# Context products against a folded output weight in a fused decoder layer

## The chip, the core and the metric

The kernel runs on one core of a Trainium2 chip. The core has TensorE for matrix products (PE in the profile, its weight loads are PEld), VectorE (DVE), ScalarE (ACT), GpSimd (POOL) and SyncE (SP), which here only issues transfers. Each runs its own instruction list in order, and they meet at semaphores. The metric is the device time of one launch in microseconds.

## The reference

A decoder layer in float32 with three blocks, each followed by a residual sum and a layer norm without weights, over 16 independent items of 256 tokens and 128 channels:

```python
x = _layernorm(x + _L0_attn_ref(x, ...))            # selective state space block
x = _layernorm(x + _L0_xattn_ref(x, ctx_768, ...))  # 8 heads over a shared context
x = _layernorm(x + _L0_ffn_ref(x, ...))             # 8 experts, the best 2 of a token count
```

The first block projects to 256 channels and a gate, convolves four taps, derives a step `dt` and rows B and C (16 states each), runs `h = exp(dt*A)*h + dt*u*B` along the tokens for 16 states of 256 channels, and sums `h*C` over the states. The second block attends with 8 heads of 128 to 1024 context rows of 96 channels, the same rows for all items. The third weighs `square(relu(x @ w1)) @ w2` of eight experts by routing weights.

## The kernel before

Items go through a software pipeline. `run_pipeline` calls `iteration(i)` on each engine for i from -3 to 17, the middle ones in a hardware loop. In one iteration an engine serves several items at once: the front of item `jf = i+2` (projections, convolution, step), the scans of `js = i+1`, the heads of item i, routing and experts of `jx = i-1`, the last norm of `jo = i-2`. An iteration has eight slots h, one for each head, and the order of work within a slot is written out by hand for each engine. LAG = 2 shifts the heads: in slot h the scores are those of `g = 8*i + h - 2`, and the row maxima those of `g + 3`.

**Heads.** The query side is folded with the key weight (`wqk`), so a head's query has 96 channels. Two heads form a pair of 512 columns. For a pair's score tile of 128 keys (eight tiles a pair) `scores` makes three products in a reduced float32 form (L412 to L414) into one of two banks `st`, and ScalarE takes the exponential into `p_t` (L675). The row maximum that is subtracted comes from two products per 128 queries (`row_gaps` L435, `row_sums` L445), an absolute value on ScalarE (L714) and one VectorE reduction (`row_max` L987); `rows` (L495) transposes the maxima. `weigh` (L422) multiplies a tile of exponentials with the context itself, extended by a column of ones:

```python
m = mm(gb[0:CD + 1, :], ctx_1[:, kt, :], p_t[:, kt, :, :].rearrange("p a q -> p (a q)"), start=kt == 0, stop=kt == KT - 1)
```

The context is the operand that stays, 512 columns of exponentials move. After eight tiles ScalarE copies `gb` to `g_t` (L774), and for each head `weigh_values` (L515) multiplies `g_t` with `wvo`, the folded value and output weight, into bank `mb`, which the front of other items uses too. VectorE takes the reciprocal of the denominator (L1096) and accumulates into `acc` (L1103, two instructions a head).

**Scans.** GpSimd makes `db = dtu * B` (`drive`, L859), ScalarE the decay `da`, VectorE the scan, its product with C and the sum (`scan` L965, `read_out` L973, `add_state` L979). SCANS lists which states go in which slot: slots 0 to 7 have 1, 2, 3, 3, 1, 2, 1 and 3 scans. After the last one VectorE gates the sum to `y` (L1071), TensorE projects it (L576), VectorE adds the residual (L1079). `b_all` and `c_all` hold all 16 rows of an item, each broadcast over 128 partitions by SyncE's loads out of a scratch tensor in memory.

**Norm, routing, experts.** The second norm of `jx` has its statistics in slot 3 and its result in slot 4; routing (L1058 to L1123) is in slot 5; the four pairs of experts (`expert_hidden`, `expert_outs` L476) lie in slots 5, 6, 7 and 0 (EXPERT_SLOTS).

Ahead of iteration -1 `fold` builds the folded weights, once.

Of the kernel before, what the change touches and what calls it, by code (L numbers as in the profile page):

```python
# [38 lines left out]
EXPERT_SLOTS = (5, 6, 7, 0)  # L39
# [7 lines left out]
def valid_head(g):  # L47
    return not isinstance(g, int) or 0 <= g < B * HEADS

# [20 lines left out]
def experts_at(i, h):  # L70

    return (i - 1, h - EXPERT_SLOTS[0]) if h else (i - 2, PAIRS - 1)

# [18 lines left out]
def decoder(nc, d, out):  # L92
    with ExitStack() as ctx:
# [18 lines left out]
        def outs_bank(j):  # L112
# [23 lines left out]
        ctx_1 = sb("ctx_1", [128, KT, CD + 1])  # L136
# [3 lines left out]
        wvo = sb("wvo", [CD + 1, HEADS, H + 1])  # L140
# [29 lines left out]
        b_all = sb("b_all", [128, N, L])  # L170
        c_all = sb("c_all", [128, N, L])
# [25 lines left out]
        g_t = sb("g_t", [CD + 1, 2, L])  # L197
        rden = sb("rden", [128, QT])
# [19 lines left out]
        relu = sb("relu", [128, 2, L])  # L218
        hid = sb("hid", [128, 2, L])
# [11 lines left out]
        wvo_zeroed = sem("wvo_zeroed")  # L231
# [71 lines left out]
        g_full = sem("g_full")  # L303
        g_t_ready = sem("g_t_ready")
        z_full = sem("z_full")
        rden_ready = sem("rden_ready")
        acc_added = sem("acc_added")
# [15 lines left out]
            (wv_t[:, :, :], d["wv_t"]), (wo[:, :, :], d["wo"]), (out_w[:, :, :], d["out_w"]), (ctx_1[:, :, 0:CD], d["ctx"]),  # L323
# [5 lines left out]
        CONSTS = 7  # L329
# [6 lines left out]
        def _(sp):  # L336
# [6 lines left out]

            def iteration(i):
                jn, jf, js, jo = i + 3, i + 2, i + 1, i - 2
                if valid(jf):
                    for c in range(4):
                        if due(past := 32 * jf):
                            sp.wait_ge(bc_loaded[c], past)
# [8 lines left out]
                if valid(jf):  # L358

# [3 lines left out]
                    for c in range(4):  # L363
                        s = slice(4 * c, 4 * c + 4)

                        if due(jf):
                            sp.wait_ge(hc_ready, N * (jf - 1) + 4 * c + 4)
                        sp.dma_start(b_all[:, s, :], bc_dram[s, :].partition_broadcast(128)).then_inc(bc_loaded[c], 16)
# [10 lines left out]
        def _(pe):  # L379
# [36 lines left out]
            def weigh(g, h, c, pairs):  # L416
# [6 lines left out]
                if kt == KT - 1:  # L423
                    m.then_inc(g_full, 1)
# [798 lines left out]
```

## Time and profile before

| what | value |
|---|---|
| median of three runs | 1483.93 us (1480.01 to 1484.29) |
| the profiled execution, its own time | 1483.57 us |
| its span in the profile | 1481.7 us |
| busy share TensorE, VectorE, ScalarE, GpSimd | 90%, 87%, 70%, 41% |
| mean granted TensorE clock | 0.948 of full speed |
| transfers | 79.08 MB, 53 GB/s over the span |

The busy time of TensorE counts modelled ends of pipelined matmuls. A float32 product appears as two matmul instructions, each with its own weight load. The chain of waits follows the work that ended last back from its end, and so shows what a piece took when others waited for it.

### The profile page before, as it was taken

What the parts mean: (1) busy time and instruction counts of PE and PEld (TensorE: products, weight loads), DVE (VectorE), ACT (ScalarE), POOL (GpSimd) and SP (SyncE); (2) the same over time, 40 slices, a digit from 0 to 9 for tenths busy, and PEclk for the clock granted to TensorE, in tenths of its full rate; (3) what the DMA queues carried; (4) which work ended last, traced back from release to release, by engine and by line L of the source; (5) the groups of instructions that cost most, each with busy time, mean ns of one, the idle gap of its engine ahead of it and who ended that gap; (6) DMA issues with size and microseconds to landing.
All of it is one profiled execution on the core that took longest, in us unless ns stands there. A gap on an engine that the chain in (4) does not pass through costs nothing.

```text
span 1481.7 us, 23254 instructions
## 1 busy us (share of the span) xinstructions
PE 1328.5 (90%) x5696; PEld 873.8 (59%) x5696; DVE 1284.5 (87%) x2990; ACT 1032.0 (70%) x2330; POOL 604.3 (41%) x517
## 2 busy tenths in 40 slices
PE   4137999999999999999999999999999999989996
PEld 3024656666575666666565666656566666657664
DVE  4989899999999999999999999999999999986333
ACT  4436777777877777686877777687777767765652
POOL 3644435344543444344444434345353524441000
PEclk9556999999999999999999999999999999999997
DMA  7030303021211203021210302021110302100000
GB/s 244 8 118 24 99 4 119 4 87 40 87 40 32 89 4 118 7 86 39 86 35 4 120 4 95 29 86 39 55 66 4 121 1 87 36 4 1 5 0 8
DMA packets 33875, 79.08 MB, mean 53 GB/s; under 512 B 4864, under 2 KB 16448, under 8 KB 33824
## 3 DMA queue, kind: packets, MB, share of 16 engines
q1 hardware_dynamic: 33376, 78.29, 16.1%
q8 instruction: 21, 0.34, 0.1%
q10 hardware_dynamic: 448, 0.20, 0.1%
q14 instruction: 30, 0.25, 0.1%
HBM read 75.86 MB, written 2.62 MB: 53 GB/s over the span
## 4 chain that ended last, share of the span: by engine, by line
PE 49%; DVE 27%; issue 10%; ACT 4%; DVEq 1%; ACTq 0%
PE gb L422 17%; DVE state L965 13%; DVE state L973 5%; PE st L412 5%; PE st L413 5%; PE st L414 5%; PE fb L476 3%; PE gaps L435 3%; PE sums L445 3%; DVE ysum L979 3%; PE mb L515 3%; DVE acc L1153 2%; PE mb L576 1%; DVE acc L1103 1%; PE fb L461 1%
## 5 line engine op out<-in xcount | busy, mean ns | idle before, releaser
L422 PE MATMUL gb<-p_t,ctx 128*97 128x512 f32 x1024 | 539.8, 609 | 0.0
L675 ACT ACTIVATE p_t<-st 128x512 f32<-128x512 f32 x512 | 305.0, 596 | 188.4 <-PE st L414 186.8
L965 DVE TENSOR_TENSOR_SCAN state<-da,db 128x512 f32<-128x512 f32 x256 | 396.8, 1550 | 13.1 <-POOL db L859 4.1
L412 PE MATMUL st<-q_hi,key_hi 97*128 97x512 f32 x512 | 368.2, 719 | 0.0
L873 POOL TENSOR_TENSOR q_lo<-q_all,q_hi 96x256 fp32r<-96x256 f32 x128 | 100.3, 784 | 606.6 <-ACT q_all L757 591.9
L859 POOL TENSOR_TENSOR db<-dtu,b_all 128x512 f32<-128x512 f32 x256 | 340.7, 1348 | 8.4 <-DVE state L965 8.3
L684 ACT ACTIVATE da<-dt,a_neg 128x256 f32<-128x256 f32 (+1 forms) x512 | 228.7, 505 | 18.1 <-POOL dt L901 12.6
L987 DVE CUSTOM_DVE_ANT_0 larger<-sums,w 128x512 f32<-128x512 f32 x256 | 175.8, 687 | 47.6 <-PE sums L445 41.7
L413 PE MATMUL st<-q_lo,key_hi 97*128 97x512 f32 x512 | 204.6, 400 | 0.0
L414 PE MATMUL st<-q_hi,key_lo 97*128 97x512 f32 x512 | 203.4, 397 | 0.0
L714 ACT ACTIVATE w<-gaps 128x512 f32<-128x512 f32 x256 | 154.1, 602 | 65.7 <-PE gaps L435 64.2
L973 DVE TENSOR_TENSOR state<-state,c_all 128x512 f32<-128x512 f32 x256 | 178.0, 695 | 16.1 <-DVE state L965 0.5
L979 DVE TENSOR_TENSOR ysum<-ysum,state 128x512 f32<-128x512 f32 x256 | 175.7, 686 | 9.0
L422 PEld LDWEIGHTS gb<-p_t,ctx 128*97 128x97 f32 x1024 | 152.1, 168 | 34.8 <-ACT p_t L675 7.7
L445 PE MATMUL sums<-key_sum,q_hi 96*128 96x512 f32 x256 | 138.3, 540 | 37.9 <-DVE mx L987 37.8
L412 PEld LDWEIGHTS st<-q_hi,key_hi 97*128 97x128 f32 x512 | 99.2, 194 | 108.5 <-issue 82.5
L413 PEld LDWEIGHTS st<-q_lo,key_hi 97*128 97x128 f32 x512 | 99.8, 195 | 97.6 <-issue 94.7
L435 PE MATMUL gaps<-key_gap,q_hi 96*128 96x512 f32 x256 | 113.0, 441 | 18.5 <-ACT q_all L757 15.8
L414 PEld LDWEIGHTS st<-q_hi,key_lo 97*128 97x128 f32 x512 | 97.5, 191 | 22.8
L445 PEld LDWEIGHTS sums<-key_sum,q_hi 96*128 96x128 f32 x256 | 49.3, 193 | 97.5 <-DVE mx L987 87.6
L435 PEld LDWEIGHTS gaps<-key_gap,q_hi 96*128 96x128 f32 x256 | 48.8, 191 | 62.8 <-ACT q_hi L754 32.7
L1103 DVE SCALAR_TENSOR_TENSOR acc<-mb,rden,acc 128x128 f32<-128x128 f32 x256 | 78.1, 347 | 7.8 <-POOL acc L878 2.9
(147 smaller groups left out, 2005.0 us busy)
## 6 DMA issues: line engine op xcount, KB each, us to landing
b_all<-bc_rows SPq DMA_DIRECT2D x64, 512.0 KB, 3.9
c_all<-bc_rows SPq DMA_DIRECT2D x64, 512.0 KB, 5.9
x_t<-in_x_t SPq DMA_DIRECT2D x16, 128.0 KB, 2.1
x_tok<-in_x SPq DMA_DIRECT2D x16, 128.0 KB, 2.1
out<-out_tok SPq DMA_DIRECT2D x16, 128.0 KB, 4.7
w<-in_w SPq DMA_DIRECT2D x2, 512.0 KB, 6.9
p_t<-in_wq_t SPq DMA_DIRECT2D x1, 512.0 KB, 6.1
p_t<-in_wo SPq DMA_DIRECT2D x1, 512.0 KB, 7.4
```

The lines of the kernel that those rows point to most:

```text
L412: mm(st[c % 2][:, :], key_hi[:, ks], hi, start=True, stop=False)
L413: mm(st[c % 2][:, :], key_hi[:, ks], lo, start=False, stop=False)
L414: mm(st[c % 2][:, :], key_lo[:, ks], hi, start=False, stop=True).then_inc(st_full, 1)
L422: m = mm(gb[0:CD + 1, :], ctx_1[:, kt, :], p_t[:, kt, :, :].rearrange("p a q -> p (a q)"), start=kt == 0, stop=kt == KT - 1)
L435: mm(gaps[:, :], q_hi[0:CD, h, 128 * qt:128 * qt + 128], key_gap[:, :], start=True, stop=True).then_inc(gaps_full, 1)
L445: mm(sums[:, :], q_hi[0:CD, h, 128 * qt:128 * qt + 128], key_sum[:, :], start=True, stop=True).then_inc(sums_full, 1)
L675: fn(p_t[:, CH * (h % 2) + c, :, :], st[c % 2][:, :].rearrange("p (a q) -> p a q", a=2), ACT.Exp).then_inc(p_ready, 1)
L684: m = fn(da[:, n % RING, ct, t], dt[:, ct, t], ACT.Exp, scale=a_neg[:, ct, n:n + 1])
L859: tt(db[:, n % RING], dtu[:, :, :], b_all[:, n:n + 1, :].to_broadcast([128, CT, L]), ALU.mult).then_inc(db_ready, 1)
L965: v.tensor_tensor_scan(state[:, :], da[:, n % RING].rearrange("p c t -> p (c t)"), db[:, n % RING].rearrange("p c t -> p (c t)"), 0.0, ALU ...
L973: v.tensor_tensor(states, states, c_all[:, n:n + 1, :].to_broadcast([128, CT, L]), ALU.mult).then_inc(hc_ready, 1)
L979: v.tensor_tensor(ysum[:, :, :], ysum[:, :, :], state[:, :].rearrange("p (c t) -> p c t", c=CT), ALU.add).then_inc(ysum_done, 1)
```

## The change

`weigh` no longer multiplies exponentials with the context. A new array `vals` holds, for each of the eight key tiles and each head, the context times that head's folded weight (128 channels), 32 KB in each partition. It is made once, in iteration -1, by 16 products on TensorE (`first_values`) that ScalarE copies (`keep_values`), and it takes the place of `ctx_1`, `g_t` and the long-lived `wvo`. The exponentials of one head and 128 queries are now the operand that stays, and 128 columns of `vals` move, four products a tile, into the four quarters of `gb`. `weigh_values` is gone, and VectorE reads the pair out of `gb` once, in the even slots.

The last channel of the folded weight is subtracted from all channels (`shifted_weights`, which leaves the following norm as it was), and the free last column of `vals` is one, so that the denominator comes out in column 127.

`b_all` and `c_all` hold 8 of the 16 rows; row n lies at n % 8, and its load waits until row n - 8 was read out. SyncE's loads are four separate points of an iteration. The second norm, routing and experts move one slot forward (slots 2 and 3, 4, and 4 to 7), the last norm to slots 0 and 1, and the order within the slots changes on all engines.

```diff
-EXPERT_SLOTS = (5, 6, 7, 0)
+EXPERT_SLOTS = (4, 5, 6, 7)
+HALF = N // 2
...
+def value_parts(h):
+    return range(2 * KT * h // FIRST, 2 * KT * (h + 1) // FIRST)
...
-        b_all = sb("b_all", [128, N, L])
-        c_all = sb("c_all", [128, N, L])
+        b_all = sb("b_all", [128, HALF, L])
+        c_all = sb("c_all", [128, HALF, L])
...
+            def rows_loaded(j, c):
+                s, k = slice(4 * c, 4 * c + 4), slice(4 * c % HALF, 4 * c % HALF + 4)
+                if due(past := N * j + 4 * c + 4 - HALF):
+                    sp.wait_ge(hc_ready, past)
+                sp.dma_start(b_all[:, k, :], bc_dram[s, :].partition_broadcast(128)).then_inc(bc_loaded[c], 16)
+                sp.dma_start(c_all[:, k, :], bc_dram[N + 4 * c:N + 4 * c + 4, :].partition_broadcast(128)) \
+                    .then_inc(bc_loaded[c], 16)
...
                 if valid(js):
+                    rows_loaded(js, 2)
...
+                if valid(jo):
+                    sp.wait_ge(normed[2], QT * (jo + 1))
+                    sp.dma_start(out_dram[jo], out_tok[:, :, :]).then_inc(out_stored, 16)
+                if valid(js):
+                    rows_loaded(js, 3)
                 if valid(jf):
...
                     sp.wait_ge(bc_stored, 16 * (jf + 1))
...
+                    for c in range(2):
+                        rows_loaded(jf, c)
...
+            def first_values(k):
+                kt, half = k // 2, k % 2
+                if k >= 2:
+                    pe.wait_ge(vals_set, k - 1)
+                mm(st[half][:, :], ctx_t[:, 128 * kt:128 * kt + 128], wvo[:, 4 * half:4 * half + 4, :].rearrange("p h c -> p (h c)"),
+                   start=True, stop=True).then_inc(vals_full, 1)
...
                 if kt == 0:
                     if due(pairs):
-                        pe.wait_ge(g_t_ready, pairs)
-                m = mm(gb[0:CD + 1, :], ctx_1[:, kt, :], p_t[:, kt, :, :].rearrange("p a q -> p (a q)"), start=kt == 0, stop=kt == KT - 1)
+                        pe.wait_ge(acc_added, pairs)
+                    if isinstance(g, int) and g == 0:
+                        pe.wait_ge(vals_set, 2 * KT)
+                for a in range(2):
+                    for qt in range(QT):
+                        k = H * (QT * a + qt)
+                        m = mm(gb[:, k:k + H], p_t[:, kt, a, 128 * qt:128 * qt + 128], vals[:, kt, 2 * (h // 2) + a, :],
+                               start=kt == 0 and k == 0, stop=kt == KT - 1, skip_group_check=True)
                 if kt == KT - 1:
-                    m.then_inc(g_full, 1)
+                    m.then_inc(z_full, 1)
...
-            def weigh_values(i, g, h, hd, pairs):
...
-                for qt in range(QT):
-                    m = mm(mb[:, (H + 1) * qt:(H + 1) * qt + H + 1], g_t[:, ph % 2, 128 * qt:128 * qt + 128],
-                           wvo[:, ph, :], start=True, stop=True)
-                m.then_inc(z_full, 1)
...
-                    if valid_head(g - 1) and hd % 2 == 0:
-                        act.wait_ge(g_full, pairs)
-                        fn(g_t[:, :, :], gb[0:CD + 1, :].rearrange("p (a q) -> p a q", a=2), ACT.Copy).then_inc(g_t_ready, 1)
...
+            def shifted_weights():
+                dve.wait_ge(others_loaded, OTHERS)
+                dve.wait_ge(consts_set, CONSTS)
+                v.tensor_tensor(vals[:, 0, :, 0:H - 1], wo[:, :, 0:H - 1], wo[:, :, H - 1:H].to_broadcast([128, HEADS, H - 1]), ALU.subtract) \
+                    .then_inc(wo_shifted, 1)
...
+                    if valid_head(g - 2) and h % 2 == 0:
+                        dve.wait_ge(z_full, pairs)
+                        z = gb[:, :].rearrange("p (a q c) -> p a q c", a=2, q=QT)
+                        v.reciprocal(rden[:, :, :], z[:, :, :, H - 1]).then_inc(rden_ready, 1)
+                        dve.wait_ge(rden_ready, pairs)
...
+                        for qt in range(QT):
+                            v.scalar_tensor_tensor(acc[:, qt, 0:H - 1], z[:, 0, qt, 0:H - 1], rden[:, 0, qt:qt + 1],
+                                                   acc[:, qt, 0:H - 1], ALU.mult, ALU.add).then_inc(acc_half, 1)
+                        dve.wait_ge(acc_half, QT * pairs)
+                        for qt in range(QT):
+                            m = v.scalar_tensor_tensor(acc[:, qt, 0:H - 1], z[:, 1, qt, 0:H - 1], rden[:, 1, qt:qt + 1],
+                                                       acc[:, qt, 0:H - 1], ALU.mult, ALU.add)
+                        m.then_inc(acc_added, 1)
```

The order within a slot h after the change, where it matters (before: the accumulations of a head stood behind the first row maximum, `drive` behind `q_lo`, the residual one scan behind `y`):

- TensorE: queries, score tiles 0 and 1, `rows`, context tiles 2 and 3 of the head before, the experts' first product, the first gaps and sums, score tile 2, second gaps, score tile 3, context tile 0, second sums, the experts' second product, context tile 1.
- VectorE: routing (slot 4), the normalised `x2` (slot 3), first scan, `y` (slot 6), first read-out, the pair out of `gb` (even slots), first sum, first row maximum, second scan, second read-out, residual (slot 6), second sum, third scan, second row maximum, third read-out, experts, third sum.
- GpSimd: first `drive`, the start of `acc` (slot 4), `low_x2` (slot 3), second `drive`, `q_lo`, third `drive`.

## Rows read from the trace of the kernel before

**Rows 1.** The page's totals: busy us, share of the span, instructions.

```profile
span 1481.7 us, 23254 instructions
PE 1328.5 (90%) x5696; PEld 873.8 (59%) x5696; DVE 1284.5 (87%) x2990; ACT 1032.0 (70%) x2330; POOL 604.3 (41%) x517
```

**Rows 2.** Stretches: length; PE, PEld, DVE, ACT, POOL busy; granted clock; DMA share, GB/s.

```profile
60.00:92.60 32.60, 5.24 (x10) 2.53 (x10) 30.20 (x36) 14.24 (x32) 13.52 (x10) 0.50 0.25 98
92.60:168.50 75.90, 58.79 (x184) 36.11 (x185) 68.88 (x120) 45.95 (x103) 36.49 (x31) 0.70 0.18 60
672.70:757.50 84.80, 81.33 (x356) 53.60 (x355) 79.13 (x186) 63.52 (x146) 37.17 (x33) 0.98 0.17 54
842.40:925.60 83.20, 79.83 (x356) 52.65 (x355) 78.06 (x187) 63.55 (x146) 37.69 (x33) 1.00 0.16 55
1347.50:1481.70 134.20, 120.02 (x548) 82.62 (x546) 51.33 (x211) 65.08 (x140) 8.74 (x12) 0.94 0.01 4
```

**Rows 3.** The gated output's line: durations min/median/max in ns, first and last start.

```profile
L1071 DVE TENSOR_TENSOR y<-ysum,gate x16: 691/818/1760, 92.6 to 1347.5; 128x512 f32<-128x512 f32 x16
```

**Rows 4.** The chain of waits within one iteration: start us, us, what.

```profile
674.87 0.23 PE st L412
...
675.79 0.45 PE mb L515 x4
676.24 0.86 PE gb L422 x2
...
677.44 0.91 PE fb L476 x8
```

**Rows 5.** Groups of weight loads: busy us, mean ns; idle before.

```profile
L422 PEld LDWEIGHTS gb<-p_t,ctx 128*97 128x97 f32 x1024 | 152.1, 168 | 34.8 <-ACT p_t L675 7.7 <-issue 3.7
L515 PEld LDWEIGHTS mb<-wvo,g_t 97*128 97x128 f32 x512 | 74.6, 190 | 9.8 <-ACT g_t L774 1.5 <-issue 1.2
```

**Rows 6.** Timeline of the experts' second product: its eight weight loads, merged.

```profile
328.55 0.97 PEld L476 LDWEIGHTS fb<-w,hid 128*128 128x128 f32 x8 [0.74 <-ACT hid L705]
```

**Rows 7.** Timeline of VectorE, one head's accumulation.

```profile
676.80 0.17 DVE L1096 RECIPROCAL rden<-mb 128x2 f32<-128x2 f32 x1
677.01 0.61 DVE L1103 SCALAR_TENSOR_TENSOR acc<-mb,rden,acc 128x128 f32<-128x128 f32 x2
```

**Rows 8.** Waits in one iteration (673 to 758): us in total, times, longest.

```profile
DVE res L1079 <- PE mb L576: 1.4, 1, 1.4
...
DVE larger L987 <- PE sums L445: 0.5, 1, 0.5
```

**Rows 9.** Scan and read-out groups, the shortest scan, one beside GpSimd's products.

```profile
L965 DVE TENSOR_TENSOR_SCAN state<-da,db 128x512 f32<-128x512 f32 x256 | 396.8, 1550 | 13.1 <-POOL db L859 4.1
L965 DVE TENSOR_TENSOR_SCAN state<-da,db x256: 1218/1232/3649, 32.5 to 1343.2; 128x512 f32<-128x512 f32 x128
L973 DVE TENSOR_TENSOR state<-state,c_all 128x512 f32<-128x512 f32 x256 | 178.0, 695 | 16.1 <-DVE state L965 0.5
...
687.61 2.55 DVE L965 TENSOR_TENSOR_SCAN state<-da,db 128x512 f32<-128x512 f32 x1
685.30 3.77 POOL L859 TENSOR_TENSOR db<-dtu,b_all 128x512 f32<-128x512 f32 x3
```

**Rows 10.** The tail: output steps after 1347.5 us, and the timeline behind the last tile.

```profile
L515 PE MATMUL mb<-wvo,g_t x56: 271/275/378, 1351.2 to 1456.9; 97*128 97x129 f32 x56
1454.10 0.60 ACT L774 ACTIVATE g_t<-gb 97x512 f32<-97x512 f32 x1 [1.19 <-PE gb L422]
1458.03 0.49 DVE L992 BATCH_NORM_STATS2 stats<-acc 128x6 f32<-128x128 f32 x2
```

**Rows 11.** Timeline of the start: VectorE's low weight parts, TensorE's wait for `u`.

```profile
47.66 1.65 DVE L952 TENSOR_TENSOR wqk_lo<-wqk,wqk_hi 128x768 fp32r<-128x768 f32 x1
65.08 2.02 PE L613 MATMUL mb<-u,xp_w 128*96 128x256 f32 x4 [21.27 <-POOL u L910]
```

**Rows 12.** Transfers by issue: count, KB each, median us to landing.

```profile
c_all<-bc_rows SPq DMA_DIRECT2D x64, 512.0 KB, 5.9
```

More of the change, by code:

```diff
@@ L389, in fold @@
                         m.then_inc(fold_full, 1)
+                pe.wait_ge(wo_shifted, 1)
                 for h in range(HEADS):
                     half = (sums, gaps)[h // 4]
-                    m = mm(half[0:CD, 128 * (h % 4):128 * (h % 4) + 128], wv_t[:, h, :], wo[:, h, :], start=True, stop=True)
+                    m = mm(half[0:CD, 128 * (h % 4):128 * (h % 4) + 128], wv_t[:, h, :], vals[:, 0, h, :], start=True, stop=True)
                     if h % 4 == 3:
@@ L610, in iteration @@
                             pe.wait_ge(front_loaded, FRONT)
-                        values_read(g - 1)
                         for ct in range(CT):
                             m = mm(mb[0:G3, 0:L], xp_w[:, ct, :], u[:, ct, :], start=ct == 0, stop=ct == CT - 1)
+                        m.then_inc(mb_full, 1)
+                    if valid_head(g + LEAD) and h == HEADS - 1:
+                        row_sums(g + LEAD, nh, 1)
+                    if valid_head(g):
+                        scores(g, hd, 3)
+                    if valid_head(g):
+                        weigh(g, hd, 0, pairs)
+                    if valid_head(g + LEAD) and h < HEADS - 1:
+                        row_sums(g + LEAD, nh, 1)
+                    if valid(jf) and h == 3:
+                        pe.wait_ge(xn_ready, jf + 1)
+                        pe.wait_ge(mb_drained, front_base(jf) + 4)
+                        for ct in range(CT):
+                            m = mm(mb[:, L * ct:L * ct + L], dt_w[:, 128 * ct:128 * ct + 128], xn[0:R, :], start=True, stop=True)
                         m.then_inc(mb_full, 1)
@@ L668, in fold, with keep_values @@
                     act.wait_ge(fold_full, f + 3)
-                    fn(wvo[0:CD, 4 * f:4 * f + 4, 0:H], (sums, gaps)[f][0:CD, :].rearrange("p (h c) -> p h c", h=4),
+                    fn(wvo[:, 4 * f:4 * f + 4, :], (sums, gaps)[f][0:CD, :].rearrange("p (h c) -> p h c", h=4),
                        ACT.Copy).then_inc(fold_set, 1)
                 fn(w1_hi[:, :], w1[:, :], ACT.Copy).then_inc(w1_hi_set, 1)
+            def keep_values(k):
+                kt, half = k // 2, k % 2
+                act.wait_ge(vals_full, k + 1)
+                fn(vals[:, kt, 4 * half:4 * half + 4, 0:H - 1], st[half][:, :].rearrange("p (h c) -> p h c", h=4)[:, :, 0:H - 1],
+                   ACT.Copy).then_inc(vals_set, 1)
             def exp_scores(g, h, c):
@@ new lines, in iteration @@
+                    if valid_head(g):
+                        exp_scores(g, hd, 0)
+                    if valid(jf) and h == 2:
+                        act.wait_ge(sg_log_ready, jf + 1)
+                        fn(sg[:, :, :], sg[:, :, :], ACT.Exp).then_inc(sg_ready, 1)
+                    if valid_head(g + 2):
+                        act.wait_ge(row_full, g + 3)
+                        fn(q_hi[CD:CD + 1, h, :], sums[CD:CD + 1, 0:L], ACT.Copy).then_inc(row_ready, 1)
+                    if valid_head(g + LEAD):
+                        act.wait_ge(q_full, g + LEAD + 1)
+                        fn(q_hi[0:CD, nh, :], gaps[0:CD, 0:L], ACT.Copy).then_inc(q_hi_ready, 1)
+                        if due(past := g + LEAD - 1):
+                            act.wait_ge(q_lo_ready, past)
+                        fn(q_all[:, nh % 2, :], gaps[0:CD, 0:L], ACT.Copy).then_inc(q_all_ready, 1)
@@ new lines, in iteration @@
+                    add_part(0)
+                    if valid_head(g + LEAD):
+                        row_max(g + LEAD, 0)
+                    scan_part(1)
+                    if valid(jo) and h == 1:
+                        if due(past := 16 * jo):
+                            dve.wait_ge(out_stored, past)
+                        normalise(2, jo, out_tok, acc2)
+                    if valid(jx) and h == 2:
+                        dve.wait_ge(acc_added, pairs)
+                        moments(1, jx, acc)
```

468 lines of the change are left out of this document (195 added, 273 removed).

## The prediction

> **What bounds the kernel now.** I began with the totals [rows 1]: TensorE is covered for 90% of the span, so it looks like the bound, but matmul ends are modelled, and VectorE stands close behind. The second view is the busy time by stretch [rows 2]. Before the first gated output `y` at 92.6 us TensorE is nearly idle and VectorE full; between two `y` of the middle (84.8 and 83.2 us) VectorE is busy 79.1 and 78.1 us and TensorE 81.3 and 79.8; after the last `y` VectorE is down to 51 of 134 us and TensorE has 120. There are 15 such intervals from 92.6 to 1347.5 us [rows 3]: the first is 75.9 us [rows 2], the other 14 average (1254.9 - 75.9)/14 = 84.2 us. So the span is about 93 us of start, 75.9 + 14 x 84.2 of steady work and 134 us of tail, and each is costed by itself.
>
> In the steady part both engines matter. The chain of waits [rows 4] gives what a matmul takes when it is the next in line, which the modelled durations hide: 0.86 us for a context tile (two instructions), 0.45 us for one head's output step, 0.91 us for eight 128x128 ones. One iteration on TensorE by these prices: 32 tiles x 0.86 = 27.5 us and 8 x 0.45 = 3.6 us for the two steps that the change touches. VectorE's idle 5.7 us of an iteration holds few real waits: 1.4 us for the output projection ahead of the residual, 0.5 us for a row sum [rows 8]; the rest is gaps of a tenth between instructions. VectorE therefore can give back only its own work and about 2.5 us of waits; it is the floor, whatever TensorE saves.
>
> **Part 1, context times folded weight.** Removed on TensorE: 1024 context instructions (32 tiles an iteration) and 8 output steps, 3.6 us. Added: each tile is four 128x128 products in float32, eight instructions, each with its own load of the exponentials. The nearest row is the experts' second product, of exactly this shape: eight weight loads in a row take 0.97 us, of which the last counts 0.19 to its own end, so they follow each other at (0.97 - 0.19)/7 = 0.111 us, and eight cost 0.89 us [rows 6]; the chain says 0.91 [rows 4]. So a tile goes from 0.86 to 0.89 (bounds 0.86, if loads vanish wholly behind the columns, and 0.91): 32 x 0.03 = +1.0 us (0 to 1.6), and TensorE's net is -3.6 + 1.0 = -2.6 us an iteration.
>
> Here a summed view speaks against the change: the recorded load time is 873.8 us now [rows 1]; without 152.1 and 74.6 [rows 5] and with 4096 loads of 0.19 us (778) it is 1425 us, nearly the span. If these loads could not overlap each other, a tile would cost 8 x 0.19 = 1.52 us. Rows 6 show them overlapping, since eight times 0.19 is 1.52 and they took 0.97, and so I keep 0.89. The Trainium skill, page Trainium Perfetto Trace Analysis, section Identifying the Most-Contended Engine, says to judge TensorE's headroom by summed LDWEIGHTS time over the window, which would call the new kernel 96% full of loads; by it the sum would be that of the load rival below, and the trace at this shape does not agree.
>
> On ScalarE the copy of `gb` to `g_t` goes (64 x 0.6 us); ScalarE is busy 63.5 of 84.8 us [rows 2], so this is worth nothing by itself. On VectorE a head now costs one reciprocal and two accumulations, 0.20 us from the reciprocal's start to the first and 0.61 for the pair [rows 7]; afterwards two heads share one reciprocal: 4 x 0.20 = -0.8 us an iteration. The accumulations stay (127 columns for 128), and the second wait, between the halves, stands where the second head's reciprocal wait stood.
>
> New is a handover: the products land in `gb` and VectorE reads them there, so the next pair's first tile waits for `acc_added` where it waited for a 0.6 us copy. Queued behind it on TensorE are the second row sums, the experts' outputs and the next slot's queries; VectorE's row maximum waits for those sums. VectorE needs 0.20 + 2 x 0.61 + gaps, about 1.6 us; between a pair's last tile and the next pair's first TensorE has nine score or row products of 0.23 us [rows 4], 2.1 us. So it fits if VectorE stands ready. In the other direction: the last tile follows the row transposes, which wait for the second row maximum of the slot before; two tiles later (1.9 us) the pair's output is there, while VectorE does a scan (1.22), a read-out (0.7) [rows 9] and, in all but one of the four even slots, experts' or routing work first. I charge 0.2 us to each of four even slots, 0.8 us (bounds 0 and 2 us a slot).
>
> **Part 2, the new order.** The residual's wait of 1.4 us [rows 8] should go: `y` is followed by read-out, two accumulations, a row maximum and a scan, over 5 us, where one scan stood. The other 1.1 us of VectorE waits go as TensorE gets 2.6 us of slack. Against that stands `drive` 12 on GpSimd, now behind `low_x2`, which waits for the normalised `x2` of the same slot; its scan is the third of slot 3, some 8 us into the slot, so I charge 0.3 us (0 to 1.5). Routing and experts go from slots 5, 6, 7, 0 to 4 to 7: slot 4, which has one scan, gets what slot 5, with two scans and the step, had; this evens VectorE's slots and is how the 1.1 us is to be had. Sum of VectorE: -0.8 - 1.4 - 1.1 + 0.8 + 0.3 = -2.2 us, less than TensorE's 2.6, so VectorE decides: 14 x -2.2 = -31 us; the first interval I leave alone.
>
> What I can't price is the meeting of scans and GpSimd. A scan takes 1.22 us alone; the mean is 1.55 [rows 9], so 256 x 0.33 = 84 us of the span are scans made longer, as at 687.61 (2.55 us) while GpSimd ran three products from 685.30. The change moves `q_lo` behind the second product of a slot, so products start at other times. I take no change, and as bounds half of the 84 either way, 42 us. The Trainium skill, page SBUF — State Buffer, section Who interferes with whom, says that the later of two such instructions blocks wholly; row 687.61 agrees.
>
> **Part 3, half the B and C rows.** Costed at nothing. The bursts of eight loads become four pairs; the last to land takes 5.9 us [rows 12]. Rows 8 to 11 go out when row 3 was read, at the end of slot 7, and are used in slot 2; rows 12 to 15 after row 7 in slot 2, ahead of use in slot 3; the two of the next item after slots 3 and 5 for slots 6 and 7. The nearest cover is one slot, 10 us, against 6 us. The queue's order (x_tok, x_t, the output's store, then rows 12 to 15) holds waits that slots 0 and 1 meet. Were it late, GpSimd and then the scan would wait, up to 6 us an iteration.
>
> **Part 4, start and tail.** VectorE is back to back from 47.66 to 92 us, and one subtraction of 1016 columns is put at its head: 1.65 us for 768 columns [rows 11], so 2.2. The second half of the fold waits for it, ScalarE behind it until about 53 us; the decays queued there are needed only after the convolution. Sixteen products for `vals` (32 x 0.86 us at the granted half clock, 27 us) go to TensorE where it is busy 5.2 of 32.6 us [rows 2] and waits 21 us for `u` [rows 11]; ScalarE's 16 copies lie in its idle time. I take +3 us (2 to 8).
>
> The tail is TensorE's. 56 instructions of output steps [rows 10] are 14 x 0.45 = 6.3 us, of which the last two lie in the closing chain; 12 x 0.45 - 48 tiles x 0.03 = -4.0 us. After the last tile came the copy at 1454.10, two output steps and accumulations, and statistics at 1458.03 [rows 10]: 3.9 us, for which 1.6 us now stand: -2.3. Together -6.3 us.
>
> Sum: 1481.7 - 31 + 3 - 6.3 = 1447.4 us of span; the profiled run took 1483.57, 1.9 more than its span and 0.4 under the median of 1483.93. So 1449 us.
>
> **Rivals.** *No gain* (0.13): what TensorE saves becomes TensorE waits, since VectorE has 0.8 us less work and gets new waits of 2.5. Steady part 0, start and tail -3: about 1480 us. For it speaks VectorE at 93 to 94%. *Slower by the handover* (0.13): VectorE reaches `gb` ahead of TensorE in the even slots and stands there. The gain is gone at 34/(4 x 14) = 0.6 us more per even slot; at 1 us it is 56 - 34, so 1506 us. Against it: TensorE is the one with slack. *Loads bind* (0.03): 512 tiles x (1.52 - 0.89) = +320 us, about 1770 us. *Scans freed* (0.14): 42 us more, 1407 us. The forecast itself (1432 to 1466) has 0.52, and 0.05 lies between it and no gain.
>
> **How the numbers follow.** Between 1408 and 1489 lie most of the freed scans, the forecast, the gap and no gain, about 0.82; the handover and the loads stay out. Faster by over 0.3% (under 1479.5; 0.3% is about what can be told from no change): 0.14 + 0.52 + 0.05 + 0.04 of no gain = 0.75; within 0.3%: 0.09; slower: 0.16.
>
> **What would show it.** The new context product at 0.111 us spacing; 8288 matmuls; `y` to `y` near 82 us; VectorE busy near 78 us of it and its wait at the residual gone; few waits at the reciprocal; TensorE now idle for several us, waiting on `acc_added` or row maxima; the last tile to the statistics in 1.6 us; first `y` near 95.6 us. Wrong would make it: mean scans far from 1.55 us, reciprocals waiting over 0.6 us in the even slots, or scans waiting for `db`.

## The result and the profile after

The kernel after takes 1553.44 us (median of four runs, 1551.41 to 1554.46), the kernel before 1483.37 beside it: 1.0475 times as long, 95% interval 1.0455 to 1.0495. Forecast were 1449 us, within 1408 to 1489, with 0.75 for faster.

First the page's totals and clock line of the kernel after, to be laid beside [rows 1]; the last line is the clock line of the kernel before. Each digit there is the granted TensorE clock in a fortieth of the span, in tenths of full speed (9 is 90% or more).

```profile
span 1550.3 us, 28031 instructions
PE 1364.6 (88%) x8288; PEld 1164.1 (75%) x8288; DVE 1324.0 (85%) x2925; ACT 1015.4 (65%) x2282; POOL 618.7 (40%) x517
PEclk9656999999997999999799999989999999989998
PEclk9556999999999999999999999999999999999997
```

VectorE has 65 instructions fewer than before and is busy 39.5 us more. Both large engines have a smaller share of a longer span: each waits more. The stretches show where. Below are three intervals from one `y` to the next, and the tail; columns as in [rows 2].

```profile
797.30:884.70 87.40, 79.91 (x516) 69.44 (x515) 81.33 (x184) 62.25 (x141) 38.38 (x32) 0.96 0.16 54
884.70:974.20 89.50, 82.04 (x516) 71.42 (x515) 81.98 (x184) 62.23 (x141) 38.38 (x32) 0.94 0.15 52
974.20:1066.90 92.70, 85.88 (x516) 74.66 (x516) 82.04 (x184) 62.24 (x142) 38.34 (x32) 0.89 0.16 50
1419.50:1550.20 130.70, 116.14 (x781) 103.42 (x779) 48.99 (x201) 60.82 (x133) 8.64 (x12) 0.94 0.01 4
```

VectorE is busy 81 to 82 us in an interval, where it was 78 to 79 [rows 2], and the granted clock has gone from 0.98 and 1.00 to 0.89 to 0.96. The first `y` starts at 98.0 us (92.6 before, [rows 3]) and the last at 1419.5:

```profile
L1081 DVE TENSOR_TENSOR y<-ysum,gate x16: 680/681/1502, 98.0 to 1419.5; 128x512 f32<-128x512 f32 x16
```

So the 68.6 us of longer span are +5.4 at the start, +66.6 in the fifteen intervals (1321.5 against 1254.9), and -3.4 in the tail (130.8 against 134.2). The steady part lost, and there the scans come first. Below are the groups of the scan and the context tile after (busy us, mean ns, idle before), and the scan's own line (min/median/max ns), beside [rows 9]:

```profile
L974 DVE TENSOR_TENSOR_SCAN state<-da,db 128x512 f32<-128x512 f32 x256 | 447.4, 1748 | 14.9 <-POOL db L863 4.1
L452 PE MATMUL gb<-vals,p_t 128*128 128x128 f32 x4096 | 569.7, 290 | 56.1 <-DVE acc L1109 56.1
```

```profile
L974 DVE TENSOR_TENSOR_SCAN state<-da,db x256: 1198/1234/3694, 32.7 to 1415.0; 128x512 f32<-128x512 f32 x128
```

The median scan is what it was, 1.23 us; the mean went from 1.55 to 1.75 us and the sum from 396.8 to 447.4, +50.6 us, because 41 scans take over 2.8 us where 4 did. The tile's line has what is new: TensorE stands 56.1 us ahead of the context tile, waiting for VectorE's accumulation. The list of waits (us in total, times, longest) has the same wait and its counterparts; the last three lines are those of the kernel before.

```profile
DVE rden L1098 <- PE gb L452: 58.9, 39, 8.8
PE gb L452 <- DVE acc L1109: 56.1, 16, 4.2
DVE larger L996 <- PE sums L476: 47.0, 22, 5.0
DVE res L1127 <- PE mb L603: 2.2, 1, 2.2
...
DVE rden L1096 <- PE mb L515: 20.5, 13, 5.3
DVE larger L987 <- PE sums L445: 41.7, 19, 5.5
DVE res L1079 <- PE mb L576: 23.8, 16, 2.3
```

Most of the waits at the row sums and at the reciprocal lay in the tail before. In the last 14 intervals the row sums cost VectorE 2.0 us an iteration for 0.5, and the reciprocal 2.2 for 0.1 (worked out from the two traces).

One interval shows how the long scans and the stand at `gb` hang together. First comes a context tile in its chain of waits, then the timeline around slots 7 and 0 (start us, length us, what; in brackets the idle time before and what ended it):

```profile
802.73 0.89 PE gb L452 x8
```

```profile
814.78 3.68 DVE L974 TENSOR_TENSOR_SCAN state<-da,db 128x512 f32<-128x512 f32 x1
814.85 2.52 POOL L863 TENSOR_TENSOR db<-dtu,b_all 128x512 f32<-128x512 f32 x2
...
820.68 0.73 POOL L905 TENSOR_TENSOR q_lo<-q_all,q_hi 96x256 fp32r<-96x256 f32 x1 [3.31 <-ACT q_all L782]
821.37 2.53 POOL L863 TENSOR_TENSOR db<-dtu,b_all 128x512 f32<-128x512 f32 x2
821.47 3.53 DVE L974 TENSOR_TENSOR_SCAN state<-da,db 128x512 f32<-128x512 f32 x1
...
826.19 0.17 DVE L1098 RECIPROCAL rden<-gb 128x4 f32<-128x4 f32 x1
827.13 0.61 DVE L1109 SCALAR_TENSOR_TENSOR acc<-gb,rden,acc 128x127 f32<-128x127 f32 x2
827.80 2.07 PE L452 MATMUL gb<-vals,p_t 128*128 128x128 f32 x8 [4.24 <-DVE acc L1109]
```

The tile is as forecast, 0.89 us. At 820.68 GpSimd's `q_lo`, held by ScalarE's `q_all`, lets go, and the last drive of slot 7 and the first of slot 0 run back to back. The scan that began within 0.1 us of them takes 3.53 us. Behind it on VectorE stand the last norm's statistics, a read-out, and only then the pair in `gb`. TensorE, whose next instruction is the following pair's first tile, stands 4.24 us, and the tile behind the stand takes 2.07 us for the 1.05 of others in this timeline. The stretches around the stand, columns as above:

```profile
818.00:823.50 5.50, 5.50 (x33) 4.26 (x31) 5.43 (x11) 3.02 (x8) 2.82 (x3) 1.00 0.50 149
823.60:827.80 4.20, 0.00 (x1) 0.00 (x1) 3.99 (x13) 3.44 (x9) 0.30 (x1) 0.69 0.34 109
827.80:831.40 3.60, 3.60 (x16) 3.50 (x17) 3.58 (x12) 0.00 (x0) 0.00 (x0) 0.50 0.00 0
831.40:836.00 4.60, 4.60 (x32) 4.26 (x32) 3.88 (x7) 2.11 (x5) 0.86 (x2) 0.93 0.00 0
```

The granted clock is 1.00 (2.4 GHz) ahead of the stand, falls during it, and is 0.50 (1.2 GHz) for the 3.6 us behind it, in which TensorE is busy throughout. So this stand cost TensorE 4.2 us and some 1.8 more, half of the 3.6.

The 41 long scans stand at the same three places of an iteration: 14 behind `q_lo` and two drives, as at 814.78 (3.7 us), 13 and 13 behind two drives, as at 821.47, and one in the first iteration.

### The profile page after: what moved, and what is told of

Same layout as the page of the kernel before. It is cut to its first block, busy times and chain, and to the rows that moved or that the text cites. A ratio compares the mean times of both kernels' runs of the same rounds, so it can differ in the third digit from the quotient of the medians.

```text
span 1550.3 us, 28031 instructions
## 1 busy us (share of the span) xinstructions
PE 1364.6 (88%) x8288; PEld 1164.1 (75%) x8288; DVE 1324.0 (85%) x2925; ACT 1015.4 (65%) x2282; POOL 618.7 (40%) x517
## 4 chain that ended last, share of the span: by engine, by line
PE 56%; DVE 25%; issue 16%; ACT 1%; DVEq 1%; POOL 0%; DMA 0%; SPq 0%; ACTq 0%; POOLq 0%
PE gb L452 24%; DVE state L974 8%; PE st L437 5%; PE st L438 5%; PE st L439 5%; DVE ysum L988 5%; DVE state L982 4%; PE fb L507 3%; PE gaps L466 3%; PE sums L476 3%; PE sums L526 1%; DVE acc L1175 1%; PE mb L603 1%; DVE acc L1105 1%; PE mb L572 1%
## 5 line engine op out<-in xcount | busy, mean ns | idle before, releaser
L452 PE MATMUL gb<-vals,p_t 128*128 128x128 f32 x4096 | 569.7, 290 | 56.1 <-DVE acc L1109 56.1
L452 PEld LDWEIGHTS gb<-vals,p_t 128*128 128x128 f32 x4096 | 540.8, 204 | 82.4 <-DVE acc L1109 46.7
L974 DVE TENSOR_TENSOR_SCAN state<-da,db 128x512 f32<-128x512 f32 x256 | 447.4, 1748 | 14.9 <-POOL db L863 4.1
L679 ACT ACTIVATE p_t<-st 128x512 f32<-128x512 f32 x512 | 295.4, 591 | 140.7 <-PE st L439 140.1
L905 POOL TENSOR_TENSOR q_lo<-q_all,q_hi 96x256 fp32r<-96x256 f32 x128 | 110.8, 865 | 362.3 <-ACT q_all L782 362.3
L437 PE MATMUL st<-q_hi,key_hi 97*128 97x512 f32 x512 | 217.6, 425 | 0.0
L476 PE MATMUL sums<-key_sum,q_hi 96*128 96x512 f32 x256 | 119.5, 467 | 4.0 <-DVE mx L996 4.0
L437 PEld LDWEIGHTS st<-q_hi,key_hi 97*128 97x128 f32 x512 | 99.9, 195 | 12.1
L526 PEld LDWEIGHTS sums<-ident_r,mx 128*97 128x97 f32 x256 | 39.2, 172 | 71.4 <-DVE mx L996 63.1
L776 ACT ACTIVATE q_hi<-sums 1x256 fp32r<-1x256 f32 x128 | 48.2, 376 | 57.5 <-PE sums L526 56.2
L526 PE MATMUL sums<-ident_r,mx 128*97 128x128 f32 x256 | 45.7, 261 | 43.2 <-DVE mx L996 43.2
```

The source lines that it names most:

```text
L437: mm(st[c % 2][:, :], key_hi[:, ks], hi, start=True, stop=False)
L452: m = mm(gb[:, k:k + H], p_t[:, kt, a, 128 * qt:128 * qt + 128], vals[:, kt, 2 * (h // 2) + a, :], start=kt == 0 and k == 0, stop=kt == KT ...
L476: mm(sums[:, :], q_hi[0:CD, h, 128 * qt:128 * qt + 128], key_sum[:, :], start=True, stop=True).then_inc(sums_full, 1)
L679: fn(p_t[:, CH * (h % 2) + c, :, :], st[c % 2][:, :].rearrange("p (a q) -> p a q", a=2), ACT.Exp).then_inc(p_ready, 1)
L974: v.tensor_tensor_scan(state[:, :], da[:, n % RING].rearrange("p c t -> p (c t)"), db[:, n % RING].rearrange("p c t -> p (c t)"), 0.0, ALU ...
```

## The experiments

There are three theories. **C**: scans collide with GpSimd's drives more often, VectorE is late, and the rest follows. **H**: the hand-over of `gb` in slot 0 costs by itself. **P**: the product itself costs it, by its eight short instructions a tile or by the hand-over of `gb`. C was first tied to one edit, the place of `q_lo`. The table has all kernels: the ratio is given as its 95% interval, y to y is the mean of the last 14 intervals in us, and the last column counts scans that overlap two or more drives. That count says nothing of how long a scan waits: before, 33 scans overlap two drives and take 2.6 us on average, in e4 31 do and take 3.6.

| kernel | us | ratio to before | scan mean us | over 2.8 us | y to y | beside two drives |
|---|---|---|---|---|---|---|
| before | 1483.37 | | 1.550 | 4 | 84.2 | 33 |
| after | 1553.44 | 1.0455 to 1.0495 | 1.748 | 41 | 88.9 | 58 |
| e1, `q_lo` first | 1625.31 | 1.0906 to 1.0959 | 2.006 | 40 | 94.1 | 42 |
| e2, pair read early | 1538.58 | 1.0343 to 1.0378 | 1.690 | 28 | 88.3 | 45 |
| e3, both | 1618.96 | 1.0825 to 1.0974 | 1.923 | 39 | 93.1 | 40 |
| e4, before, `q_lo` late | 1546.52 | 1.0380 to 1.0428 | 1.575 | 29 | 88.5 | 31 |
| e5b, product, old order | 1720.83 | 1.1573 to 1.1612 | 1.648 | 31 | 99.9 | 34 |
| e6, before, half rows | 1482.26 | 0.9984 to 1.0003 | 1.548 | 4 | 84.2 | 33 |
| e7, before, drive cut | 1416.45 | 0.9529 to 0.9561 | 1.261 | 1 | 80.1 | 17 |
| e8, after, drive cut | 1391.68 | 0.9371 to 0.9403 | 1.280 | 0 | 78.4 | 16 |
| e15, after, paced by 3 | 1491.18 | 1.0039 to 1.0075 | 1.593 | 14 | 84.8 | 30 |
| e9, after, paced by 2 | 1440.52 | 0.9694 to 0.9727 | 1.359 | 0 | 81.5 | 0 |
| e11, e9 and pair early | 1463.39 | 0.9850 to 0.9887 | 1.358 | 0 | 83.1 | 0 |
| e12, e9 and `q_lo` last | 1430.48 | 0.9626 to 0.9658 | 1.338 | 0 | 80.7 | 0 |
| e10, before, paced by 2 | 1422.55 | 0.9578 to 0.9610 | 1.305 | 0 | 80.2 | 0 |
| e13, after, by read-out | 1417.52 | 0.9543 to 0.9576 | 1.351 | 0 | 79.6 | 0 |
| e14, before, by read-out | 1425.73 | 0.9592 to 0.9624 | 1.316 | 0 | 80.2 | 0 |

**e1: `q_lo` back to the head of the slot**, on GpSimd in the kernel after.

```diff
+                    if valid_head(g + LEAD):
+                        pool.wait_ge(q_all_ready, g + LEAD + 1)
+                        tt(q_lo[0:CD, nh, :], ...)
                     drive_part(0)
...
                     drive_part(1)
-                    if valid_head(g + LEAD):
-                        pool.wait_ge(q_all_ready, g + LEAD + 1)
-                        tt(q_lo[0:CD, nh, :], ...)
                     drive_part(2)
```

> The changed kernel with GpSimd's q_lo put back to the head of each slot, as before the change. Theory C (collisions: scans are held up by GpSimd products that now start at other times): mean scan falls from 1.75 to about 1.55 us, and of the 70 us lost some 50 come back, near 1503 us. Theory H (handover: TensorE stands 4.2 us in slot 0 of each iteration until VectorE has read the pair out of gb, and then runs at the lower granted clock): the scans may get shorter, but the pair is still read behind a scan, so at most a quarter comes back, 1535 to 1553 us, and the wait on the accumulation stays over 3 us an iteration.

It took 1625 us, slower than either theory had it. Since `q_all` now comes later on ScalarE, GpSimd stands for it 907.6 us instead of 362.3, and all drives of a slot come behind it; the scan mean is 2.01 us. So putting `q_lo` back does not undo the loss. Blocks of GpSimd products are what the long scans have in common: 39 of the 40 over 2.8 us overlap two or more drives.

**e2: slot 0's pair read at the head of the slot**, the same lines of VectorE moved up, and **e3**, e1 and e2 together.

```diff
+                    if valid_head(g - 2) and h in (0,):
+                        take_pair()
...
-                    if valid_head(g - 2) and h % 2 == 0:
+                    if valid_head(g - 2) and h % 2 == 0 and h not in (0,):
+                        take_pair()
```

> The changed kernel with the pair of slot 0 read out of gb at the head of the slot, ahead of the first scan. Theory H: the 4.2 us wait of TensorE goes, and with it the clock's fall, 4.2 to 5.5 us an iteration, so 1470 to 1490 us. Theory C: the scans stay at 1.75 us, VectorE has as much to do as ever, and the time stays above 1530 us.

> The two edits together. If the two causes are separate, the gains add: near 1445 us. If the handover wait is only what long scans lead to, it equals q_lo's edit alone; if long scans only matter through the handover, it equals the early read alone.

The stand at `gb` is gone, and TensorE stands at the row sums for VectorE's row maxima instead (the tile's group, then the list of waits, of e2):

```profile
L452 PE MATMUL gb<-vals,p_t 128*128 128x128 f32 x4096 | 558.2, 286 | 0.3 <-DVE acc L1064 0.3
```

```profile
PE sums L476 <- DVE mx L996: 48.8, 17, 3.2
```

Of 56 us of stand, some 45 came back under another name (48.8 here, 4.0 in the kernel after), and the time fell by 15 us. H falls as the main cause: VectorE is late, and `gb` is only where that is first felt. e3 says the same of e1: the early read takes nothing from it that is clear of the noise.

**e4: the kernel before with `q_lo` behind the second drive**, the edit of e1 in reverse.

```diff
-                    if valid_head(g + LEAD):
-                        pool.wait_ge(q_all_ready, g + LEAD + 1)
-                        tt(q_lo[0:CD, nh, :], ...)
                     drive_part(0)
...
                     drive_part(1)
+                    if valid_head(g + LEAD):
+                        pool.wait_ge(q_all_ready, g + LEAD + 1)
+                        tt(q_lo[0:CD, nh, :], ...)
                     drive_part(2)
```

> The kernel before with one edit: GpSimd's q_lo behind the second product of a slot, as the change has it. Theory C: mean scan rises from 1.55 to about 1.75 us and the time by some 50 us, to 1530. Theory H: the scans may rise, but without the handover nothing stands still for it: 1484 to 1500 us.

One line moved on an engine 41% busy costs 4.0%, nothing else changed: 29 scans over 2.8 us for 4, and VectorE busy 1316.2 us for 1284.5. H had 1500 us at most and missed. C had the scan mean at 1.75 us and missed that: it moved by only 0.025 us, 6.4 us in sum. Other instructions of VectorE grew beside the drives too (the routing's first addition from 2.7 to 14.9 us in sum, a step of the convolution from 13.1 to 22.5), and in the rest of the 63 us VectorE waits.

**e5b: the product without the new order.** The kernel before gets `vals`, the four products a tile and the pair read from `gb`, with half rows; norm, experts and `q_lo` stay where they were. The core:

```diff
-                    if valid_head(g - 1) and hd % 2 == 0:
-                        act.wait_ge(g_full, pairs)
-                        fn(g_t[:, :, :], ...).then_inc(g_t_ready, 1)
...
-                        pe.wait_ge(g_t_ready, pairs)
-                m = mm(gb[0:CD + 1, :], ctx_1[:, kt, :], ...)
+                        pe.wait_ge(acc_added, pairs)
+                for a in range(2):
+                    for qt in range(QT):
+                        m = mm(gb[:, k:k + H], p_t[:, kt, a, 128 * qt:128 * qt + 128], vals[:, kt, 2 * (h // 2) + a, :], ...)
```

> The kernel before with the product alone: folded values on chip, exponentials as stationary operand, eight of sixteen rows resident, the pair read from gb by VectorE; every engine keeps the order of work of the kernel before (norm and experts not moved, q_lo at the head of the slot on GpSimd). Theory O (the loss is in the order, which lets drives and scans fall together and makes VectorE late): the forecast's own saving of VectorE and TensorE appears, 1440 to 1470 us, scans at about 1.55 us. Theory P (the loss belongs to the product: its eight short tiles or the hand-over of gb): 1520 to 1560 us, and TensorE still stands at gb for VectorE.

Both theories, O (the order) and P, missed by far: 1721 us. In the old order VectorE comes to the pair late in the slot; its list of waits and one place of the timeline:

```profile
PE gb L452 <- DVE acc L1117: 190.9, 62, 6.4
```

```profile
813.00 2.08 PE L452 MATMUL gb<-vals,p_t 128*128 128x128 f32 x8 [6.21 <-DVE acc L1117]
```

TensorE stands in nearly every pair (62 of 64). The kernel after, with the new order, has 56.1 us of this stand. So the order is not a mere loss beside a product that gains: the product needs it.

**e6: half the rows, on the kernel before.**

```diff
-        b_all = sb("b_all", [128, N, L])
-        c_all = sb("c_all", [128, N, L])
+        b_all = sb("b_all", [128, HALF, L])
+        c_all = sb("c_all", [128, HALF, L])
```

> The kernel before with only the half-resident B and C rows and the loads in the order of the kernel after. Theories O and P alike: the row loads lie under other work, 1478 to 1492 us. Rival R (rows come late, VectorE and GpSimd wait for them): 1500 us or more, with waits on the rows in the list.

No difference: 1482.26 against 1483.26 us, and the same scan mean. Part 3 was costed rightly at nothing.

**e7 and e8: the drive cut to 4 of 256 columns**, in the kernel before and in the one after. This leaves most of `dt*u*B` out of the recurrence.

```diff
-                tt(db[:, n % RING], dtu[:, :, :], b_all[:, n:n + 1, :].to_broadcast([128, CT, L]), ALU.mult).then_inc(db_ready, 1)
+                tt(db[:, n % RING, :, 0:4], dtu[:, :, 0:4], b_all[:, n:n + 1, 0:4].to_broadcast([128, CT, 4]), ALU.mult).then_inc(db_ready, 1)
```

> The kernel before with GpSimd's drive over 4 of 256 columns of each row (the rest of the drive is left at zero, so dt*u*B is left out of the recurrence except in those columns). Takes away most of what scans can collide with. Theory C (scans lose their time to GpSimd's drives): scans fall from 1.55 to below 1.35 us on average, 50 us or more off VectorE; 1400 to 1445 us. Rival (scans are long for another reason): scan mean stays over 1.45 us, 1465 us or more.

> The kernel after with the same cut of GpSimd's drive (the drive left out except in 4 of 256 columns). Theory C: scans as short as in the same cut of the kernel before, and the change then gives what was forecast: 15 to 40 us below the cut kernel before. Theory P or an order that hurts through other waits than the collisions: still 40 us or more above the cut kernel before.

The scan line of e7, then that of e8 with its context product:

```profile
L966 DVE TENSOR_TENSOR_SCAN state<-da,db 128x512 f32<-128x512 f32 x256 | 322.8, 1261 | 12.1 <-ACT da L684 3.1
```

```profile
L452 PE MATMUL gb<-vals,p_t 128*128 128x128 f32 x4096 | 529.4, 277 | 0.7 <-ACT p_t L679 0.5
L975 DVE TENSOR_TENSOR_SCAN state<-da,db 128x512 f32<-128x512 f32 x256 | 327.6, 1280 | 13.9 <-POOL db L863 3.1
```

With little to collide with, the change gives 1416.45 - 1391.68 = 24.8 us, the stand at `gb` falls from 56.1 to 0.7 us, and the mean granted clock is 0.970 where the kernel after had 0.916. The cut takes 67 us from the kernel before and 162 from the one after. So the measured loss of 70 us splits into 95 us that go with the drives and 25 that the change saves without them. P falls, and theory C holds for the drives as a whole, no longer for one edit. The cut also makes the rest of GpSimd's work come sooner; e9 does without that.

One wait of VectorE does not go with the drives. At the reciprocal it stands nearly as long in e8 (57.1 us) as in the kernel after (58.9):

```profile
DVE rden L1099 <- PE gb L452: 57.1, 49, 8.8
```

**e9, e10, e15: the drive paced.** Nothing is left out; a drive waits for a later scan, so that it can't run far ahead and fall in blocks. e9 is the kernel after and e10 the one before, both with the wait two scans back; e15 is the kernel after with three (four is what it was).

```diff
-                if due(past := N * js + n + 1 - RING):
+                if due(past := N * js + n - 1):
                     pool.wait_ge(scan_done, past)
```

> The kernel after, but a drive on GpSimd waits until the scan two before its own is done, not four before: it can then no longer run ahead in blocks of two and three, and starts as a scan ends, beside VectorE's read-out and add. Nothing is left out. Theory C (a scan loses most beside two drives in a row): the scans over 2.8 us, 41 in the kernel after, are nearly gone, the scan mean falls to 1.3 to 1.45 us, TensorE's standing at gb goes with them: 1400 to 1460 us. Rival W (the tighter wait makes drives late, VectorE waits for db): waits of VectorE's scan for GpSimd of 60 us or more and 1520 us or above.

> The kernel before with the same tighter wait. Theory C: its 84 us of scan excess fall by half or more, 1425 to 1465 us, and the paced kernel after lies 15 to 40 us below it. If the order or the hand-over of gb hurts on its own, the paced kernel after lies above it. Rival W: 1500 us or more.

> The kernel after with the drive waiting for the scan three before its own. Theory C: blocks of three go and some of two stay; scan mean between 1.36 and 1.75 us, and a time between the kernel after and its paced form in proportion, 1470 to 1530 us. Rival (a threshold: only the tight wait parts the drives): 1545 us or more.

The kernel after went from 1553 to 1491 to 1441 us as the wait went from four to three to two, with 41, 14 and no scans over 2.8 us. Three groups of e9:

```profile
L452 PE MATMUL gb<-vals,p_t 128*128 128x128 f32 x4096 | 533.6, 278 | 12.5 <-DVE acc L1109 12.5
L863 POOL TENSOR_TENSOR db<-dtu,b_all 128x512 f32<-128x512 f32 x256 | 342.3, 1338 | 321.0 <-DVE state L974 320.9
L974 DVE TENSOR_TENSOR_SCAN state<-da,db 128x512 f32<-128x512 f32 x256 | 347.9, 1359 | 15.0 <-POOL db L863 4.1
```

GpSimd now stands 320.9 us for the scan, and no scan but the first waits for its drive (4.1 us, once, as before). The rival W (the tighter wait makes the drives late) falls. But the same wait takes 61 us from the kernel before, and e10 lies 18 us below e9, where 15 to 40 above had been expected. That part of the expectation failed, and it had been set down as the sign that the order or the hand-over hurts on its own. The trace of e9 shows another cost: paced drives start as a scan ends, and in the order after they fall on other work of VectorE.

```profile
823.02 1.27 POOL L863 TENSOR_TENSOR db<-dtu,b_all 128x512 f32<-128x512 f32 x1 [2.41 <-DVE state L974]
823.45 1.18 DVE L1010 TENSOR_SCALAR x<-res,mean_var,rstd 128x128 f32<-128x128 f32 x2 [0.51 <-ACT rstd L695]
```

The norm's two subtractions take 0.60 us elsewhere (the last norm's in the kernel after, 1547.46) and 1.18 here. Over e9 the subtractions of the last and the first norm and the routing sum `ahead` cost 12.7 + 9.5 + 14.2 us more than in e8, from their sums in the two traces. That is about twice the 18 us.

**e11, e12, e13, e14: where the paced drives fall.** e11 is e9 with the edit of e2. e12 is e9 with `q_lo` behind `drive_part(2)`. e13 is e12, and e14 is e10, with most drives held until the read-out of the scan that they waited for:

```diff
-                    pool.wait_ge(scan_done, past)
+                    pool.wait_ge(scan_done if n in (4, 10, 13) else hc_ready, past)
```

> The paced kernel after, with slot 0's pair read at the head of the slot. Theory C: without the long scans VectorE comes to the pair in time anyway, so within 10 us of the paced kernel after. Theory H (the hand-over in slot 0 costs by itself): 15 us or more below it.

> The paced kernel after, with q_lo behind the slot's third drive, so that GpSimd's wait for ScalarE's q_all holds back no drive of its own slot. Theory C with q_all as the cause of the blocks: fewer scans beside two drives than in the paced kernel after, 0 to 15 us faster. Rival: the drive after q_lo only moves into the next slot, within 5 us or slower.

> The paced kernel after with q_lo last, but a drive waits for the read-out two before (for drives 4, 10 and 13, behind which two scans stand close together, still for the scan). Theory C: the instructions that a drive stretched in the paced kernel (the subtractions of norm, the routing product, y: about 5 us an iteration) come back to their own length, 3 us an iteration or more, 1375 to 1410 us, below the paced kernel before. Theory P (the change costs by itself what the paced kernels differ by): 1425 us or more.

> The paced kernel before with the same later start of its drives. Its trace shows little that a drive still stretches, so theory C: within 8 us of 1423. Rival: the drive now reaches into the next scan, 1435 us or more.

e11 is 23 us slower than e9, outside what either theory had (C within 10 us, H 15 or more below). Reading the pair early makes VectorE stand where it could work (60.6 us at the reciprocal for 45.0 in e9), so H is out from the other side too. e12 gains 10 us, within C's 0 to 15; no scan lay beside two drives in e9 either, so it is not that count that fell. e13 is at 1417.5 us, below the 1425 of P but short of the 1410 that C had set, and 8.2 us below e14 on the same chip. In e13 `ahead` is back at its own length, but `y` is now met by a drive and `q_lo` (1.57 us for 0.68), and another routing step by a later drive. e13 is the fastest kernel that computes everything, 0.956 of before (0.9543 to 0.9576); e10, the kernel before with one changed wait, is at 0.959. That the change's full 25 us can be had beside whole drives was not reached; 8 us was.

Not settled: which of the moved lines on ScalarE, VectorE and GpSimd brings the drives onto the scans. e1 and e4 show that moving `q_lo` alone can cost 4 to 5% in either order, and it stands in one of the three blocks of the kernel after.

## Why the prediction was wrong

The step that failed is in Part 2, "What I can't price is the meeting of scans and GpSimd", with "I take no change, and as bounds half of the 84 either way, 42 us". No reason stood beside the nought. Measured are +50.6 us of scan time, beyond the bound, and the bound was thought of as time added once. It is not: a VectorE made late makes TensorE stand at `gb`, the granted clock falls to 0.50 behind the stand, and VectorE's own wait for row sums goes from 0.5 to 2.0 us an iteration (0.1 in e8). e7 and e8 price it all at 95 us.

**TensorE.** The tile was right where nothing stands: 0.89 us in the chain, as forecast, and the loads, which cover 1164.1 us of the span, are not the bound: in e8 they cover 1111.5 of 1389.2 us and the change gains. The loads rival is out. Behind a stand the same eight take 2.07 us.

**VectorE's own work.** Reciprocals fell from 21.3 to 11.5 us in sum, 0.6 us an iteration for 0.8. The residual's wait went from 16 times to one of 2.2 us. The pair with the drives cut, e7 and e8, gives 80.1 - 78.4 = 1.7 us an iteration where 2.2 were forecast. That it came so near is partly luck: the wait at the reciprocal grew by 1.5 us (2.2 in e8, 0.6 in e7) where 0.8 was charged, and the small gaps between VectorE's instructions, which had no term, gave 0.5 us back (worked out from the last 14 intervals of both traces).

**The handover.** The text said that it "fits if VectorE stands ready", and charged VectorE 0.2 us a slot. In slot 0 VectorE did not stand ready: TensorE stood there for its accumulation 16 times, up to 4.2 us. With short scans this is 0.7 us; in the old order it is 190.9 (e5b). The other direction was sized too small: VectorE stands 2.2 us an iteration at the reciprocal, most of it in slots 4 and 6, where 0.8 was charged. This is a cost of the product, with the drives cut or whole. It makes 0.54 us an even slot, short of the 0.8 at which the handover rival had the gain gone, and e8 gains 25 us in spite of it. That rival had a real wait, but not what made the kernel slower.

**Rows** cost nothing (e6). **Start**: +5.4 us, within the 2 to 8. **Tail**: -3.4 us for -6.3; the last tile to the statistics took 1.55 us (1525.10 to 1526.65), as forecast, so it was the rest of the tail that gave less.

Two of the three signs of being wrong came: mean scans at 1.75 us, and reciprocals that wait 1.2 us in slot 6. The third did not, as scans waited for `db` no more than before (4.1 us, once). The chances missed too: scans made shorter had a rival and 0.14, while scans made longer had none, with bounds of 42 us either way and a third of a microsecond on every scan in [rows 9].

## What to carry to other kernels

When a change reorders an engine that shares something with the engine at the bound, cost the meetings slot by slot: list which products of the one can start while which instruction of the other runs, and which wait releases two of them together. A producer that is allowed to run far ahead runs in blocks; a tighter wait, which adds idle time on an engine that has it, was worth 61 us on the kernel before. Count the inputs that an instruction of VectorE reads from SBUF, the memory in which GpSimd's operands lie: here the scans, with both inputs there, were held, and the read-outs, with one, were not. Before removing a buffer between two engines, ask who is late at the place where it stood.

## What was not expected of the hardware

A scan beside one drive lost 0.3 us on average, beside two in a row up to 2.5 us: 58 scans that overlap two drives hold 110 of the 135 us of scan excess of the kernel after, worked out from its trace with 1.22 us as a scan's own length. The Trainium skill, page SBUF — State Buffer, section Who interferes with whom, says the instruction that issues first has the shared port and the other blocks wholly. The trace agrees on the whole block: all 92 scans over 1.4 us of the kernel after start while a GpSimd product is under way, and each ends 1.09 us after the end of one. The scan at 814.78 begins 0.07 us ahead of the two drives, but `q_lo` is running then:

```profile
810.76 1.28 POOL L888 TENSOR_TENSOR gate<-vz,gs 128x512 f32<-128x512 f32 x1 [8.10 <-ACT gs L796]
811.82 1.31 DVE L974 TENSOR_TENSOR_SCAN state<-da,db 128x512 f32<-128x512 f32 x1
812.00 2.21 POOL L863 TENSOR_TENSOR db<-dtu,b_all 128x512 f32<-128x512 f32 x1
814.16 0.73 POOL L905 TENSOR_TENSOR q_lo<-q_all,q_hi 96x256 fp32r<-96x256 f32 x1
```

The scan at 811.82 comes in as `gate` ends, and the drive behind `gate` takes 2.21 us. By the recorded starts the first does not always go first: the scan at 814.78 is passed by two drives that start 0.07 and 1.30 us behind it. What decides whether a waiting scan or the next product goes first is not shown by these runs.

The same section says that a VectorE instruction with two inputs in SBUF contends with a GpSimd instruction that reads there. Scans, `y` and `ahead` have two such inputs and do so here. The read-outs and the sums take one input, `state`, from PSUM, the other on-chip memory, into which TensorE's products go, and are not held: in e9, 99 read-outs and 103 sums start while a drive is under way, none longer than 0.70 us.

```profile
L982 DVE TENSOR_TENSOR state<-state,c_all x256: 673/694/700, 34.6 to 1304.6; 128x512 f32<-128x512 f32 x128
```

So a drive that runs beside a read-out or a sum cost these nothing.
